# A vision transformer block with two expert sets: PV with V as the weights, routing inside the attention pipeline, resident rows

### Which function is being tuned?

```python
h = layernorm(patches @ W.T + b (class token in front) + pos) * gamma + beta
x = layernorm(h)
q, k, v = split(x @ w_qkv.T)                  # 12 heads of 16, rotary turn on q and k
p = softmax(causal(q @ k.T / 4));  h = h + (p @ v) @ w_proj.T
x = layernorm(h)
pc, pu = softmax(x @ Wsc + bsc), softmax(x @ Wsu + bsu)      # two routers, 4 experts each
common = ffn(x, expert argmax(pc)) * pmax_c/pmax_c           # 192 -> 768 -> gelu -> 192
dropped = rank of pmax_c within its expert >= 3152           # 12,608 tokens / 4
unique = ffn(x, expert argmax(pu)) * pmax_u/pmax_u
h = h + common + dropped * unique
```

### What does the change do?

- PV: V (32 columns, 17 of them used) is the weight operand and the probabilities stream, four heads side by side in four groups of 32 output partitions. ScalarE copies the result, TensorE turns it back, and VectorE normalises.
- Scores: a head's stack has 48 or 49 rows instead of 127 or 128, and two heads stand in the two halves of the partitions. The nine score groups become four units over a pair of banks, without a second pair. q and k are stored so that a stack is loaded in longer runs.
- Normalisations move from VectorE to ScalarE. The normalised rows, the residual rows and a few numbers of routing stay in one SBUF row of ten held images; the round trip of h through HBM goes.
- The router's product is one plain float32 product; its softmax, argmax and positions for the first set are made in batches of four images inside the pipeline, in eight pieces. GpSimd scatters whole rows into sorted order from there.
- The first expert set reads its sorted rows by plain DMA, over a fixed 53 tiles, with three weight buffers, and writes output rows instead of adding. The bisection and the second set's positions run between its tiles. Layer one's contraction is packed as 128 and 64 + 64 rows, 30 products instead of 36.
- The second set's first two tiles (weights, indices, rows) are fetched before the first set ends.
- Loops over images are unrolled in the program text.

```diff
-SLOTS = 9
+SLOTS = 10
+BATCHES = [(4 * b, 4) for b in range(15)] + [(60, 2), (62, 2)]
+UNIT = [[("near", 0, 5, 0)], [("near", 5, 6, 0), ("far", 0, 2, T)], [("far", 2, 4, 0)], [("far", 4, 6, 0)]]
...
-                        pe.matmul(o[0], pr[:, h, 0:T], va[:, 0, h, :], start=True, stop=True)
-                        pe.matmul(o[1], pr[:, h, T:ROWS], va[:, 0, h, :], start=True, stop=False)
-                        mm = pe.matmul(o[1], p1[at.u % 2][:, h, :], va[:, 1, h, :], start=False, stop=True)
+                    wait(pe, masked, at, UNITS, quad + 2)
+                    bank, cols = (o_bank, quad * ROWS) if quad < 2 else (m_bank, 0)
+                    pr, va = p0[at.u % 2], v_aug[at.v]
+                    for j in range(4):
+                        h = 4 * quad + j
+                        pe.matmul(bank[32 * j:32 * j + VW, cols:cols + ROWS], va[:, 0, h * (D + 1):h * (D + 1) + VW],
+                                  pr[:, h, :], start=True, stop=False, skip_group_check=True)
+                    for j in range(4):
+                        h = 4 * quad + j
+                        mm = pe.matmul(bank[32 * j:32 * j + VW, cols + T:cols + ROWS],
+                                       va[:, 1, h * (D + 1):h * (D + 1) + VW],
+                                       p1[at.u % 2][:, h, :], start=False, stop=True, skip_group_check=True)
                     mm.then_inc(pv_done, 1)
+                def o_turn(at):
...
+                    for t in range(2):
+                        for quad in range(QUADS):
+                            mm = pe.transpose(q_bank[t][0:T, quad * 128:(quad + 1) * 128],
+                                              o_t[:, quad, t * T:(t + 1) * T], identity[:])
+                    mm.then_inc(o_tr, 1)
...
+                def scores(at, unit):
...
+                    wait(pe, max_done, at, UNITS, unit)
...
+                        for sl in range(a, b):
+                            for par in range(2):
+                                st = slice(64 * par, 64 * par + KS)
+                                mm = pe.matmul(s_banks[:, par, at0 + (sl - a) * n:at0 + (sl - a + 1) * n],
+                                               q[st, sl, rows], k[st, sl, 0:n], start=False, stop=True,
+                                               skip_group_check=True)
                     mm.then_inc(s_done, 1)
+                def scores_t(at, unit):
...
+                    wait(pe, exp_done, at, UNITS, unit)
...
+                                st = slice(64 * par, 64 * par + KS + 1)
+                                mm = pe.matmul(t_banks[:, par, at0 + (sl - a) * n:at0 + (sl - a + 1) * n],
+                                               k[st, sl, keys], q[st, sl, ROWS - n:ROWS], start=True, stop=True)
                     mm.then_inc(t_done, 1)
...
+                def normalised(at, n, src, dst, done):
+                    wait(act, shift_done[n], at, 1, 1)
+                    for t in range(2):
+                        ins = act.activation(dst[:, t, :], src[:, t, :], ACT.Identity, bias=shift[n][:, t:t + 1],
+                                             scale=rstd[n][:, t:t + 1])
+                    ins.then_inc(done, 1)
...
+                def sort_rows(j, t):
...
+                    pool.indirect_dma_start(sorted_rows, bass.IndirectOffsetOnAxis(ap=plan["pos_c"][:, g:g + 1], axis=0),
+                                            packed[j % HELD][:, t, :], None, bounds_check=LIST - 1,
+                                            oob_is_err=False).then_inc(sorted_in[j % HELD], 16)
...
+def common(nc, sb, sem, psum, identity, plan, used, first, expert_in, sorted_rows, unique_list, w_parts, b1, b2, out):
...
+                        pe.matmul(out_, w[:, q, 0, f], x_[:, 0, :], start=True, stop=False)
+                        pe.matmul(out_, w[:, q, 0, f], low[:], start=False, stop=False)
+                        pe.matmul(out_, w[:, q, 1, f], x_[:, 0, :], start=False, stop=False)
+                        q += Q1 // 2
+                        pe.matmul(out_, w[:, q, 0, f], x_[:, 1, :], start=False, stop=False)
+                        mm = pe.matmul(out_, w[:, q, 1, f], x_[:, 1, :], start=False, stop=True)
...
+                def body(k):
+                    test(k, 1, narrow)
+                    x_lo(tile(k - 1))
+                    test(k, 0, count_above)
+                    late(2 * (k - LATE))
+                    parts(tile(k - 2), 0)
+                    parts(tile(k - 2), 1)
+                    parts(tile(k - 2), 2)
+                    test(k, 0, narrow)
+                    late(2 * (k - LATE) + 1)
+                    result(tile(k - 3))
+                    test(k + 1, 1, count_above)
```

More of the change, by code:

```diff
@@ L71 @@
 BISECT = 26
+DEEP = 5
+EARLY = 4
+LATE = (BISECT - EARLY + 1) // 2
+FOLD_AT = LATE + 6
+PLACE_FROM = FOLD_AT + 2
+SETS_C = 3
+CLEAR_AT = 8
+FETCH_AT = TILES_C - 12
 WC = 2 * C
@@ L129, in reg_wait, with wait, run_steps, uses_until @@
     eng.wait_ge(sem, value)
[L132 to L166, removed]
+def wait(eng, sem, at, k, add, most=None):
+    v = k * at.n + add
+    if most is not None:
+        v = min(v, most)
+    if v > 0:
+        eng.wait_ge(sem, v)
+def run_steps(body):
+    for n in range(IMAGES + LAST):
+        body(Step(n))
+def uses_until(step, slot, uses):
+    return sum(min(max(step - p // SLOTS + (p % SLOTS <= slot), 0), IMAGES) for p in uses.values())
+def use_count(at, use, uses):
+    lag, slot = divmod(uses[use], SLOTS)
+    return uses_until(at.n + lag, slot, uses)
 def split3(eng, out, a_hi, a_lo, b_hi, b_lo, first, last):
@@ L199, in program @@
[L199 to L202, removed]
+        plan = dict(keys=sb("keys", [T, EXPERTS, NT]), hot_u=sb("hot_u", [T, EXPERTS, NT]),
+                    pos_c=sb("pos_common", [T, NT], U32), valid=sb("valid", [T, 2]),
+                    lower=sb("lower", [T, T], BF16), ones16=sb("ones16", [T, T], BF16), ones=sb("ones", [T, NT]),
+                    base=sb("base", [T, EXPERTS]), number=sb("number", [T, EXPERTS]),
+                    tables=sb("tables", [1, SETS * COLUMNS], I32), slot=sb("slot", [1, TABLE], I32),
+                    ends=sb("ends", [1, EXPERTS], I32),
+                    work=[sb(f"table_{n}", [1, TABLE]) for n in ("slot", "row", "expert", "over", "flag")],
+                    few=[sb(f"few_{n}", [1, EXPERTS], dt) for n, dt in (("rows", I32), ("tiles_i", I32), ("tiles", F32),
+                                                                         ("sum", F32), ("jump", F32))])
@@ new lines, in bank_over, with ending, batch_of, fast @@
+        def bank_over(eng, at, use):
+            s, uses = shared[use]
+            eng.wait_ge(s, use_count(at, use, uses))
+        def ending(n):
+            return next((b for b, (f, c) in enumerate(BATCHES) if f + c - 1 == n), None)
+        def batch_of(n):
+            return next(b for b, (f, c) in enumerate(BATCHES) if f <= n < f + c)
+        def fast(b):
+            return sum(BATCHES[b]) - 1 >= FAST_FROM
+        def ready_step(b):
+            return sum(BATCHES[b]) - 1 + LAST + (2 if fast(b) else 4)
@@ new lines, in attention, with prefix_step, runs_of @@
+        turn_of = []
+        for j in range(IMAGES):
+            before = turn_of[j - 1] if j else 0
+            turn_of.append(max(ready_step(batch_of(j)) + 1, before + (1 if before < IMAGES + 2 else j % 2)))
+        def prefix_step(b):
+            return sum(BATCHES[b]) - 1 + LAST + (2 if fast(b) else 3)
+        def runs_of(b):
+            f, c = BATCHES[b]
+            at = f % HELD
+            head = min(c, HELD - at)
+            return [(at, 0, head)] + ([(0, head, c - head)] if head < c else [])
@@ L476, in step @@
                 def step(s):
+                    i = s.image
+                    store_chunk(Step(s.n - 1))
                     load_chunk(s)
-                    if not (s.static and s.n == 0):
-                        load_x(s.image(0))
-                    place_max(s.image(4))
-                    store_h(s.image(1))
-                    load_h(s.image(5))
-                    stack(s.image(2))
-                    store_rows(s.image(6))
-                    store_chunk(s)
-                run_steps(sp, step)
@@ new lines, in step @@
+                    qk(i(2), 1)
+                    for quad in range(QUADS):
+                        pv(i(6), quad)
+                    scores(i(4), 2)
+                    scores_t(i(5), 0)
+                    v(i(2))
+                    o_turn(i(6))
+                    n2_turn(i(7))
+                    scores(i(4), 3)
+                    scores_t(i(5), 1)
+                    att_turn(i(6))
+                    qk_turn(i(2), 0)
+                    qk_turn(i(2), 1)
+                    router(i(7))
@@ L729, in _ @@
+                    project(i(6))
+                    embed(i(0), 0)
+                    max_turn(i(4))
+                    scores(i(3), 0)
+                    scores_t(i(5), 2)
+                    embed(i(0), 1)
```

(112 more changed lines are left out.)

1889 lines of the change are left out of this document (1064 added, 825 removed).

### What does the profiler show before the change?

One profiled execution on the slowest core, in us unless ns is written; L12 is line 12 of the kernel. 1 busy time (PEld: TensorE's weight loads), 2 busy tenths in 40 slices (PEclk: granted clock), 3 DMA queues, 4 the chain that ended last, 5 costly groups with the idle time before them and its releaser, 6 DMA issues. The chain is left out here.

```text
span 2957.5 us, 65836 instructions
## 1 busy us (share of the span) xinstructions
PE 2389.6 (81%) x19513; PEld 2314.7 (78%) x19513; DVE 1760.0 (60%) x4344; ACT 793.3 (27%) x1671; POOL 1378.5 (47%) x1797
## 2 busy tenths in 40 slices
PE   3689898899988989898989898890019888888797
PEld 2689898898888988888989798880019888888797
DVE  4556666656665666565666666527825565556465
ACT  1123233222322323222332232310002332223232
POOL 3333434433443343433343343313766777777464
PEclk8777888978887889787887888855559999999899
DMA  2554655645564455555454646413022225442433
GB/s 67 94 100 101 131 112 120 136 99 114 117 132 96 108 123 114 117 115 117 105 126 107 124 107 125 85 28 15 1 58 53 42 37 103 104 101 36 119 69 81
DMA packets 286387, 276.59 MB, mean 94 GB/s; under 512 B 67269, under 2 KB 257832, under 8 KB 286070
## 3 DMA queue, kind: packets, MB, share of 16 engines
q1 hardware_dynamic: 236854, 214.23, 35.2%
q0 software_dynamic: 34048, 24.54, 5.8%
q10 hardware_dynamic: 15232, 34.45, 4.2%
HBM read 324.51 MB, written 105.98 MB: 146 GB/s over the span
## 5 line engine op out<-in xcount | busy, mean ns | idle before, releaser
L1122 POOL TENSOR_SCALAR_AFFINE_SELECT s_p_k<-s_p_k 100x200 f32<-100x200 f32 (+1 forms) x576 | 295.7, 514 | 944.0 <-ACT s_p_k L785 943.9
L785 ACT ACTIVATE s_p_k<-psum 100x400 f32<-100x400 f32 x576 | 289.3, 502 | 754.3 <-PE psum L620 636.1
L962 DVE TENSOR_REDUCE s_row_max<-psum 100x2 f32<-100x400 f32 x384 | 215.8, 563 | 147.1 <-PE psum L591 147.1
L1661 PE MATMUL psum<-s_e_w,s_e_act_hi 128*128 128x384 f32 x864 | 274.7, 383 | 24.3 <-DVE s_e_act_lo L1761 23.5
L636 PE MATMUL psum<-s_v_aug,s_p_k 100*100 100x17 f32 x1536 | 281.6, 260 | 0.0
L637 PE MATMUL psum<-s_v_aug,s_p_k 100*100 100x17 f32 x1536 | 281.3, 260 | 0.0
L959 DVE TENSOR_REDUCE s_row_max<-psum 100x4 f32<-100x400 f32 x192 | 108.9, 567 | 255.5 <-PE psum L583 255.0
L635 PE MATMUL psum<-s_v_aug,s_p_k 100*100 100x17 f32 x1536 | 259.3, 246 | 0.1
L171 PE MATMUL psum<-s_e_xt_hi,s_e_w 96*128 96x256 f32 x888 | 252.6, 284 | 0.0
L1582 POOL DMA_INDIRECT out_rows<-s_e_y,s_e_idx_out x140 | 225.7, 1612 | 51.9 <-issue 37.2
L172 PE MATMUL psum<-s_e_xt_lo,s_e_w 96*128 96x256 f32 x888 | 249.6, 281 | 0.0
(11 more groups left out here) (214 smaller groups left out, 7038.3 us busy)
## 6 DMA issues: line engine op xcount, KB each, us to landing
s_e_w<-w_parts ACTq DMA_DIRECT2D x152, 1152.0 KB
s_x_in<-in_x SPq DMA_DIRECT2D x64, 600.0 KB, 8.4
s_q_stack<-qk_dram SPq DMA_DIRECT2D x192, 150.0 KB, 5.4
s_k_stack<-qk_dram SPq DMA_DIRECT2D x192, 150.0 KB, 6.1
w_parts<-s_w_part SPq DMA_DIRECT2D x56, 384.0 KB
qk_dram<-s_qkt_hi SPq DMA_DIRECT2D x64, 300.0 KB, 2.8
qk_dram<-s_qkt_lo SPq DMA_DIRECT2D x64, 300.0 KB, 3.2
s_w_raw<-in_w_experts SPq DMA_DIRECT2D x56, 192.0 KB, 7.6
```

The source lines that it names most:

```text
L785: act.activation(dst.rearrange("p a b -> p (a b)"), bank, ACT.Exp, scale=float(D) ** -0.5)\
L962: dve.tensor_reduce(rmax[at.u % 2][:, 1, 2 * (g - 3):2 * (g - 3) + 2], bank.rearrange("p (h k) -> p h k", h=2), AX.X, ALU.max).then_inc(ma ...
L1122: pool.affine_select(out=d, in_=d, compare_op=ALU.is_ge, fill=0.0, base=0, pattern=[[0, 4 if kind == "k1" else 2], [1, T]], channel_multip ...
L1661: pe.matmul(l2_bank[p][n], act_p[0][p][:, f, s], w2b[p][:, q, :, at:at + C], start=(f == 0), stop=False, skip_group_check=True)
```

### What were the times without the change?

| | |
|---|---|
| median of the runs | 2,987.71 us |
| profiled execution, its span | 2,957.5 us |
| TensorE matmul, weight loads | busy 2,389.6 us (81%), 2,314.7 us (78%) |
| VectorE, ScalarE, GpSimd | 1,760.0 us (60%), 793.3 us (27%), 1,378.5 us (47%) |
| matmul instructions | 19,513 |
| HBM read, written | 324.51 MB, 105.98 MB |

### What did the forecast say?

The prediction took the attention stage as setting the time: about 69 steps of 22 us (1,520 us), 45 us of routing alone, 690 us of experts and 20 us of start sum to 2,275 us; forecast 2,280 us, between 2,110 and 2,480.

### What happened to the run time?

New time over old: 0.7028, so faster.

| | before | after |
|---|---|---|
| median of the runs | 2,995.32 us (2,960.83 to 3,012.42) | 2,070.73 us (2,065.10 to 2,071.59) |
| profiled execution, its span | 2,957.5 us | 2,069.5 us |
| mean granted clock of that execution | 0.82 | 0.92 |

The ratio is 0.7028, with a 95% interval of 0.6959 to 0.7098. Ratios here are of undisturbed runs alone and can differ by a per cent or two from the ratio of two medians.

A forecast was written before the change was run, and what follows sets the result against it.

The forecast's parts named there:

- TensorE sets the step and needs 17 to 19 us: Attention pipeline: with PV and scores falling from about 14 us to 5 or 6, TensorE needs 17 to 19 us a step.
- VectorE, said to need 17 us: Attention step: VectorE loses normalisations, four rope issues and one low part, gains routing pieces; about 17 us, from 18.5.
- GpSimd, said to reach 16: Attention step: GpSimd gets the row scatters and reaches some 16 us.
- neighbouring products overlap: Attention's PV and scores: if neighbours in different groups overlap, they fall from about 14 us to 5 or 6 a step.
- round trips between engines make it 22 us a step: Attention: with engine round trips a step takes 22 us; about 69 steps make 1,520 us against 2,030.
- The old PV was costed at 8 us: Old attention step: 36 narrow products cost 6.4 to 12 us, about 8 at the granted mean clock of 0.82.
- the forecast's way to a slower kernel: Attention: no overlap, costly 200-column streams, serialising score banks, clock towards half; 33 us a step, about 3,030 us; slower: 0.02.
- routing alone shrinks from 185 to 45 us: Between attention and experts: most of routing's 185 us alone moves under attention or the first expert set, leaving 45 us.
- the experts take 690 us: Both expert sets: 718 us become 690, as 490 for 53 fixed tiles at 8.7 us with ramp, and 200 for the second.

### Why was the prediction right in direction and wrong in size?

The forecast was 2,280 us, between 2,110 and 2,480, and faster by over 2% with a chance of 0.96. Measured were 2,070.7 us and a ratio of 0.7028 (0.6959 to 0.7098): faster, but below the range.

**The main cause of the measured time** is the new form of PV together with the rest of the change to attention (called the new order here): TensorE's steps need less work, and nothing lowers its clock any more. In the changed kernel, with PV alone put back to its narrow products, the time was 2,814.7 us instead of 2,070.7: 744 us. PV's own work is about 4 us a step (6.4 us against 1.7 and 0.7 for the turn back), or some 260 us in 64 steps. The other 480 us or so are left for the clock: its mean in attention went from 1.00 to 0.69, with TensorE busy 95% of the time, no wait over 1.0 us, and hardly more idle a step (1.4 us against 1.2). In the trace it fell from 2.4 to 1.2 GHz 5 us into the narrow products and stayed there at least 16 us. Two runs bound this. Cut into six pieces the narrow PV was no better (clock 0.63, 2,953.5 us), and 3.2 us more of wide products a step (the patch embedding made twice) left the clock at 1.00 and cost 167 us.

**That cause doesn't act alone.** The length of an attention step in us, for each form of PV in each order of work:

| | narrow PV | turned PV |
|---|---|---|
| old order | 29.1 | 28.7 |
| old order, two of six stack loads | 25.2 | 24.3 |
| the same, loop written out | not run | 23.1 |
| new order | 29.6 | 18.7 |

The new PV by itself took 0.4 us off a step of the old kernel, with no difference shown in the whole (a ratio of 0.9986, 0.9956 to 1.0016), since TensorE then waited 125 us instead of 67 us in 1,000 for the score stacks. The new order without the new PV gave nothing in attention either. Together they took 10.4 us of 29.1. In the old kernel the clock fell behind waits (3.1 us of idle, then 21 us at half). With four of the six stack loads gone it still fell five times in 1,000 us for some 20 us with at most 0.6 us of idle before, among the narrow products; with PV turned as well it fell only behind idle of 1.5 to 5.3 us. The mean was 0.90 in both, as the new PV brought new waits. So either cause could stand in for the other.

**That TensorE sets the step and needs 17 to 19 us: right, the number in part by luck.** It was busy 467.54 us in 500, or 17.3 us in each of 27 steps. But the forecast took 8 or 9 us of work off a busy time of 26.5 us that the clock of 0.82 had stretched, and left the clock out. In the old kernel 161 records passed in 15.0 us at the full clock, so the 230 of a step were about 21.4 us of work (an estimate), and only some 4 us of work went; nearly 5 us came from the clock. Stretched as the old step's was (21.4 to 26 us), the new step's work would have been about 21 us. VectorE, said to need 17 us, needed 16.4; GpSimd, said to reach 16, was busy 14.1. VectorE was at 88% of the window, yet 1.0 us more work for it in each step moved the kernel by 13 us only, to 2,083.7.

**That neighbouring products overlap: right.** PV's twelve heads are recorded as sets of eight records of 200 columns, in four groups of 32 output partitions, and eight of 100. The eight of 200 lasted 337 ns each on average and the next set started 0.36 us after their first, so several ran at once. A set of sixteen passed in about 0.56 us, or 4.3 columns a ns, where a product of 384 columns alone took 0.17 us, or 2.2 a ns (in the rounded fp32r form, while PV is plain float32, so the factor of two isn't the overlap alone). The Trainium skill, "TensorE: Matmul & The Clock Gate", in its part on packing small matmuls, says that products whose outputs lie in different groups of 32 columns run at once; this trace agrees, with the 0.36 us for eight records of 337 ns.

**That round trips between engines make it 22 us a step: the step that failed.** It added 3 to 5 us of waiting to TensorE's 17 to 19, without a row for it. TensorE idled 1.2 us a step, and the step was 18.7 us. Over 69 steps 3.3 us are some 230 us: attention ended at 1,309 us and not at 1,540. With the other terms (below) that is the whole miss of 205 us in the sum. The old kernel's TensorE idled about 3 us a step, nearly all of it for the stack loads and the loop's turn (98 us in 1,000), and the change removes both: a load of a stack lands in 2.6 us instead of 5.4 to 6.1, and nothing turns back. In the old kernel, making two of the six stack loads took 274 us off; with PV turned as well, writing the loop out took off another 85 us. The round trips that are left in the new kernel, for the normalised rows and the rotated q and k, came to 33 us in 500, or 1.2 us a step.

**The clock was read as a price, not as an effect.** The old PV was costed at 8 us, its 6.4 us stretched by the mean clock of 0.82. That the clock would be 1.00 once PV was wide and the waits were gone was in no term. Of the forecast's way to a slower kernel (no overlap, serial score banks, a clock towards half) nothing came: the groups overlapped, TensorE's two kinds of wait in 500 to 1,000 us were not for the score banks, and the clock was full.

**That routing alone shrinks from 185 to 45 us: right.** 48.7 us are left between attention's end and the first expert tile, against 211.5 by the same marks. **That the experts take 690 us: nearly.** They took 711: the first set's 53 tiles were turned from 1,358.1 to 1,825.5 us, 9.0 us a tile against 8.7 forecast, and the second set, whose first tile was turned at 1,852.2 us, took the last 217 us against 200.

**What stays open.** With the same narrow products the mean clock was 0.90 in the old order with fewer loads (2,702.9 us), and 0.69 and 0.63 in the new one. In the old one they lie in six pieces over some 20 us of a 25 us step, in the new one closer together. Whether that spread is the reason wasn't tried, nor which trait of the narrow products lowers the clock, nor why a wait of about 3 us was followed by 7 us at half in one place and 21 us in another. The new order wasn't taken apart either; it is worth up to 4.4 us a step over the best variant of the old kernel, which leaves out the low parts of the scores.

### What carries over to other kernels?

Take the work of a stage at the full clock, and then ask apart what lowers the clock in it: here idle stretches of some us, and products that load 100x100 weights for 17 columns. If two things do so, removing one may show nothing, so try them together before dropping either. And don't add waiting to a step unless a row shows the wait and the change leaves its cause in place.

### What did the runs show of the hardware?

- TensorE's clock fell to half while the engine was 95 to 98% busy by the profile: products of 100x100 weights with 17 columns, means of 0.69 and 0.63. Wide products at 97% busy had 1.00. The Trainium skill, "TensorE: Matmul & The Clock Gate", in its table on why this matters, names idle gaps between bursts of products as what drops the clock. The run with a wait of 2.6 us put in agrees (half clock for about 7 us behind it); in the runs with the narrow PV the clock dropped without such a gap.
- Waits of about 3 us were followed by very different lengths of half clock: 3.1 us by 21 us and 2.7 us by some 7 us at the same line of the old kernel, 2.6 us by 7 us in the new one.
- The end of a hardware loop's long body cost TensorE 31.2 us in 8 turns (up to 6.7 us each); in a variant of the old kernel with two stack loads and PV turned, writing the loop out took off 85 us.
- The loads of the score stacks, mostly hidden behind TensorE's work, became its wait as soon as that work shrank: 67 us to 125 us in 1,000.
